# Attention maxima in tiles of 16 positions by 8 heads, scores begun in the turn of their maxima

### Which function is being tuned?

```python
x = x + attn(layernorm(x))          # x: (16, 512, 128) float32
x = x + ffn(layernorm(x))

# attn
latent = x @ Wc_down                            # 128 -> 64
q = (latent @ Wq_up).reshape(16, 512, 16, 8)
k, v = split(latent @ Wkv_up)                   # 8 channels each, shared by the heads
att = softmax(where(causal, einsum('bthd,bsd->bhts', q, k) * 8 ** -0.5, -inf))
y = einsum('bhts,bsd->bthd', att, v).reshape(16, 512, 128) @ Wc_proj

# ffn
x_int = clip(round(x / scale), -127, 127)
y = einsum('bsi,oi->bso', x_int * scale, ternary_weight - 1.0) + bias
```

### What was edited?

A tile of the maxima is now 16 positions by 8 heads, so a batch has two halves of 32 tiles. A tile's keys come from `k_max`, which holds, for each pair of 64-wide stretches, masked blocks before and behind the plain keys; one matmul covers the tile. The maxima of a half are split into three bf16 parts by GpSimd instead of VectorE, and three transfers a half put them on their rows; the selecting matmuls and the copy behind them are gone. `k_max` is filled by five transfers instead of the one of `k_mask`. The scores of batch `it-1` begin in slot 10 of turn `it`, and the projections of keys and queries move from slots 1 and 2 to slots 5 and 6; the key transfers are issued ahead of all query transfers. The first layer norm runs in the turn of its own batch, so turn -1 is gone.

```diff
-TQ = 8
+TQ = 16
+PAIR = 2 * TQ
+NPAIR = T // (2 * PAIR)
+PITCH = PAIR + T
-B_LATE = 2
-PV_LATE = B_LATE + 2
+B_FROM = 10
-STEPS = [(g, (2 * g, 2 * g + 1)) for g in range(16)] + [(i // 2, (i,)) for i in range(32, NTILE)]
+STEPS = [(p, g, tiles) for p in range(2)
+         for g, tiles in [(g, (2 * g, 2 * g + 1)) for g in range(8)] + [(i // 2, (i,)) for i in range(16, NTILE)]]
...
-        k_mask = [sb(f"k_mask{n}", [128, T], BF16) for n in range(RING)]
+        k_max = [sb(f"k_max{n}", [128, NPAIR, PITCH], BF16) for n in range(RING)]
...
+            def move_maxima(b, p, ring):
+                wait(sp, m_split, (2 * b + p + 1) * N_SPLIT)
+                for n in range(PARTS):
+                    sp.dma_start(q_rows[ring][R_M + n:R_M + n + 1, 8 * p:8 * p + 8, :].rearrange("o h t -> o (h t)"),
+                                 m_parts[:, p, n, :]).then_inc(m_moved[p], 16)
...
+                if b:
+                    move_maxima(it - 2, 1, (ring - 2) % RING)
+                    if c:
+                        wait(sp, aux_free, aux_use(it, "Cproj") + 1)
+                    sp.dma_start(xr[:, :, :], tokens(x[it - 2])).then_inc(xr_loaded, 16)
+                if q:
                     wait(sp, score_ready, (it - 2) * CHUNKS)
-                    move_queries(q1, 0, q1_done)
+                    apart(sp, it)
+                    wait(sp, max_ready, (it - 2) * NSTEP)
                     wait(sp, kf_done, it + 1)
                     sp.dma_start(k_rows[ring][0:KQ, :], kf[:, :]).then_inc(k_moved, 16)
-                    wait(sp, max_ready, (it - 2) * NSTEP)
-                    sp.dma_start(k_mask[ring][0:KQ, :], kf[:, :]).then_inc(k_moved, 16)
-                    move_queries(q2, 1, q2_done)
-                    move_queries(q3, 2, q3_done)
+                    sp.dma_start(k_max[ring][0:KQ, :, 0:PAIR],
+                                 kf[:, :].rearrange("p (n t) -> p n t", n=NPAIR)[:, :, 0:PAIR]).then_inc(k_moved, 16)
+                    for n in range(0, NPAIR, 2):
+                        width = 2 * PAIR * (n + 2)
+                        sp.dma_start(k_max[ring][0:KQ, n:n + 2, PAIR:PAIR + width],
+                                     kf[:, 0:width].rearrange("p (n t) -> p n t", n=1).broadcast_to([KQ, 2, width])).then_inc(k_moved, 16)
+                    move_queries(it, ring, q1, 0, q1_done)
+                if m:
+                    move_maxima(it - 1, 0, (ring - 1) % RING)
+                if q:
+                    move_queries(it, ring, q2, 1, q2_done)
+                    move_queries(it, ring, q3, 2, q3_done)
...
             def maxima(b, ring, place):
                 for k in PLACES[place]:
-                    g, tiles = STEPS[k]
+                    p, g, tiles = STEPS[k]
                     wait(pe, max_done, b * NSTEP + (k - 2))
                     if k == 0:
                         wait(pe, q_moved, (b + 1) * 16 * PARTS * PARTS)
-                        wait(pe, k_moved, (b + 1) * 32)
-                    width = GRP * (g + 1)
+                        wait(pe, k_moved, (b + 1) * 16 * N_K)
+                    width = PAIR * (g + 1)
+                    n64, second = divmod(g, 2)
+                    half = q_rows[ring][0:K_MAX, 8 * p:8 * p + 8, :].rearrange("k h t -> k (h t)")
                     for n, i in enumerate(tiles):
-                        q_tile = q_rows[ring][0:K_MAX].rearrange("p h a i -> p (h a i)")[:, i:H * T:NTILE]
-                        at = n * width
-                        if g:
-                            pe.matmul(max_ps[:, k % 3, at:at + width - GRP], q_tile,
-                                      k_rows[ring][0:K_MAX, 0:width - GRP], start=True, stop=True)
-                        s = pe.matmul(max_ps[:, k % 3, at + width - GRP:at + width], q_tile,
-                                      k_mask[ring][0:K_MAX, width - GRP:width], start=True, stop=True)
+                        s = pe.matmul(max_ps[:, k % 3, n * width:n * width + width], half[:, i:8 * T:NTILE],
+                                      k_max[ring][0:K_MAX, n64, PAIR * second:PAIR * second + width], start=True, stop=True)
...
-                    if slot == 1 and q:
+                    if slot == 5 and q:
                         aux_wait(it, "Qk")
...
-                    if slot == 2 and q:
+                    if slot == 6 and q:
                         aux_wait(it, "Qq")
...
-                    if slot == 10 and c:
+                    if slot == 9 and c:
                         wait(pe, xq_done, it - 2)
                         aux_wait(it, "Ctr")
...
-                    if slot == 0 and b:
-                        wait(pe, m_split, (it - 1) * 5)
-                        aux_wait(it, "Msel")
-                        for tl in range(TQ):
-                            for n in range(PARTS):
-                                s = pe.matmul(aux_ps[0:H * PARTS, NTILE * tl:NTILE * tl + NTILE],
-                                              select[:, tl, 32 - H * n:32 - H * n + H * PARTS], m_parts[:, n, :],
-                                              start=(n == 0), stop=(n == PARTS - 1))
-                        s.then_inc(aux_filled, 1)
...
+            def split_maxima(it, b, p):
+                at = (2 * b + p) * N_SPLIT
+                whole = neg_max[:, p, :]
+                wait(pool, max_done, b * NSTEP + HALF * (p + 1))
+                wait(pool, m_moved[p], b * 16 * PARTS)
+                apart(pool, it)
+                pool.tensor_scalar(m_parts[:, p, 0, :], whole, 1.0, 0.0, ALU.mult, ALU.add).then_inc(m_split, 1)
...
-                    if at == (9, 3) and c:
+                    if at == (7, 3) and c:
                         wait(dve, zb_done, it - 2)
...
```

More of the change, by code:

```diff
@@ L56 @@
 SLOTS = UNITS
-MAX_FROM, MAX_TO = 2, 46
-B_LATE = 2
-PV_LATE = B_LATE + 2
-STEPS = [(g, (2 * g, 2 * g + 1)) for g in range(16)] + [(i // 2, (i,)) for i in range(32, NTILE)]
+B_FROM = 10
+STEPS = [(p, g, tiles) for p in range(2)
+         for g, tiles in [(g, (2 * g, 2 * g + 1)) for g in range(8)] + [(i // 2, (i,)) for i in range(16, NTILE)]]
 NSTEP = len(STEPS)
+HALF = NSTEP // 2
 def step_places():
[L69 to L75, removed]
-    out = [[] for _ in range(4 * SLOTS)]
[L77 to L84, removed]
+    out = [[] for _ in range(4 * SLOTS)]
+    for half in range(2):
+        cost = [len(tiles) * PAIR * (g + 1) + 130 for _, g, tiles in STEPS[HALF * half:HALF * (half + 1)]]
+        at = 0
+        for k, c in enumerate(cost):
+            out[2 * SLOTS * half + int((at + c / 2) / sum(cost) * 2 * SLOTS)].append(HALF * half + k)
+            at += c
     return out
@@ L236, in program @@
         m_split = sem("m_split")
-        m_moved = sem("m_moved")
+        m_moved = [sem(f"m_moved{p}") for p in range(2)]
         score_ready = sem("score_ready")
@@ L303, in _, with move_queries @@
         def _(sp):
+            def move_maxima(b, p, ring):
[3 more added lines that the diff above has]
+                                 m_parts[:, p, n, :]).then_inc(m_moved[p], 16)
+            def move_queries(it, ring, part, a, done):
+                wait(sp, done, it + 1)
+                for g in range(PARTS):
+                    row = (a * PARTS + g) * D
+                    sp.dma_start(q_rows[ring][row:row + D], part[:, :]).then_inc(q_moved, 16)
@@ L304, in turn @@
             def turn(it, ring):
+                q, m, b, c = (on(it, s) for s in (has_q, has_m, has_b, has_c))
                 if on(it, has_next):
-                    wait(sp, xn_done, (it + 1) * NT)
+                    wait(sp, ln1_stats, (it + 1) * NT)
+                    wait(sp, xn_done, (it - 1) * NT)
+                    apart(sp, it)
                     sp.dma_start(xa[:, (ring + 1) % RING], tokens(x[it + 1])).then_inc(x_loaded, 16)
-                if on(it, has_b):
-                    wait(sp, aux_free, aux_use(it, "Msel") + 1)
-                    sp.dma_start(q_rows[(ring - 2) % RING][R_M:R_M + PARTS], m_rows[:, :]).then_inc(m_moved, 16)
@@ new lines, in turn @@
+                if isinstance(it, int) and it == 0:
+                    sp.wait_ge(pool_set, HOT_SET)
+                    for n in range(RING):
+                        sp.dma_start(q_rows[n][R_MASK:R_MASK + PAIR],
+                                     one_hot[:, :].rearrange("p (h t) -> p h t", h=1).broadcast_to([PAIR, H, T])).then_inc(hot_moved, 16)
+                    sp.wait_ge(pool_set, ABOVE_SET)
+                    for n in range(RING):
+                        sp.dma_start(k_max[n][R_MASK:R_MASK + PAIR], above[:, :, :]).then_inc(hot_moved, 16)
+                    sp.wait_ge(pool_set, POOL_SET)
+                    sp.wait_ge(hot_moved, 16 * N_HOT)
@@ L358, in _ @@
             pe.wait_ge(act_set, 1)
-            pe.matmul(aux_ps[:, 0:C], wdT_sb[:, :], wq_sb[:, :].rearrange("l (h d) -> l d h", d=D),
-                      start=True, stop=True)
+            for p in range(2):
```

(156 more changed lines are left out.)

287 lines of the change are left out of this document (91 added, 196 removed).

### What did one profiled run look like?

One profiled execution on the slowest core, in us unless ns is written; L12 is line 12 of the kernel. 1 busy time (PEld: TensorE's weight loads), 2 busy tenths in 40 slices (PEclk: granted clock), 3 DMA queues, 4 the chain that ended last, 5 costly groups with the idle time before them and its releaser, 6 DMA issues.

```text
span 786.7 us, 19461 instructions
## 1 busy us (share of the span) xinstructions
PE 685.3 (87%) x6182; PEld 447.6 (57%) x6182; DVE 524.9 (67%) x1325; ACT 436.8 (56%) x846; POOL 409.0 (52%) x604
## 2 busy tenths in 40 slices
PE   3169999999998999998999989899999999897862
PEld 1146666565765757665666757565666756563321
DVE  2058767778784778777577778668677767776122
ACT  3101667566564757665565747556665756565740
POOL 8120536556561756656374736546374736545453
PEclk9995999999996999999899999889999999999985
DMA  4534334232331524232241514223241514100010
GB/s 101 81 39 64 48 48 55 37 65 33 69 44 47 63 48 53 47 60 29 58 56 46 68 44 60 41 44 42 58 55 46 66 32 63 36 1 23 9 28 14
DMA packets 51707, 37.81 MB, mean 48 GB/s; under 512 B 3536, under 2 KB 51600, under 8 KB 51600
## 3 DMA queue, kind: packets, MB, share of 16 engines
q1 hardware_dynamic: 50528, 36.19, 30.1%
q10 hardware_dynamic: 1072, 0.27, 0.2%
HBM read 8.66 MB, written 4.19 MB: 16 GB/s over the span
## 4 chain that ended last, share of the span: by engine, by line
PE 72%; DVE 10%; issue 5%; DMA 4%; POOL 4%; ACT 2%; SPq 1%; DVEq 0%; POOLq 0%; ACTq 0%
PE max_ps L433 20%; PE pv_ps L408 19%; PE score_ps L382 7%; PE score_ps L385 5%; DVE neg_max L648 4%; PE max_ps L435 3%; PE score_ps L391 3%; PE aux_ps L465 2%; PE aux_ps L523 2%; PE aux_ps L489 2%; PE aux_ps L482 2%; DMA q_rows<-q 2%; PE aux_ps L418 2%; DVE xq L749 2%; DVE z_hi L746 2%
## 5 line engine op out<-in xcount | busy, mean ns | idle before, releaser
L648 DVE TENSOR_REDUCE neg_max<-max_ps 128x1 f32<-128x352 f32 (+31 forms) x768 | 374.8, 516 | 171.3 <-PE max_ps L435 165.6
L561 ACT ACTIVATE probs<-score_ps 128x512 f32<-128x512 f32 x640 | 349.4, 602 | 164.2 <-PE score_ps L382 124.9
L832 POOL TENSOR_SCALAR_AFFINE_SELECT probs<-probs 128x512 f32<-128x512 f32 x256 | 216.9, 860 | 293.1 <-ACT probs L561 292.0
L433 PE MATMUL max_ps<-k_rows,q_rows 96*128 96x16 bf16 (+30 forms) x992 | 284.6, 331 | 1.9 <-DVE neg_max L648 1.9
L433 PEld LDWEIGHTS max_ps<-k_rows,q_rows 96*128 96x128 bf16 x992 | 174.2, 182 | 116.3 <-DVE neg_max L648 69.6
L435 PEld LDWEIGHTS max_ps<-k_mask,q_rows 96*128 96x128 bf16 x1024 | 194.8, 203 | 37.1 <-DMA q_rows<-q 19.1
L435 PE MATMUL max_ps<-k_mask,q_rows 96*128 96x16 bf16 x1024 | 182.9, 191 | 20.5 <-DMA q_rows<-q 18.8
L408 PE MATMUL pv_ps<-probs,v_ones 128*32 128x512 f32 (+3 forms) x2048 | 186.8, 462 | 6.4 <-ACT y_raw L567 5.6
L382 PE MATMUL score_ps<-q_rows,k_rows 99*128 99x512 bf16 x256 | 87.9, 398 | 3.6 <-DMA q_rows<-m_rows 3.6
L385 PE MATMUL score_ps<-q_rows,k_rows 99*128 99x384 bf16 x256 | 79.6, 334 | 6.4 <-issue 4.2
L408 PEld LDWEIGHTS pv_ps<-probs,v_ones 128*32 128x32 f32 x2048 | 48.5, 111 | 58.6 <-issue 39.1
(11 more groups left out here) (94 smaller groups left out, 673.2 us busy)
## 6 DMA issues: line engine op xcount, KB each, us to landing
q_rows<-q SPq DMA_DIRECT2D x144, 128.0 KB
xa<-in_L_attn_x_dram SPq DMA_DIRECT2D x16, 256.0 KB, 3.1
xr<-in_L_attn_x_dram SPq DMA_DIRECT2D x32, 128.0 KB, 2.9
out_dram<-o_sb SPq DMA_DIRECT2D x32, 128.0 KB, 2.4
q_rows<-one_hot SPq DMA_DIRECT2D x3, 512.0 KB, 8.5
k_rows<-kf SPq DMA_DIRECT2D x16, 72.0 KB
k_mask<-kf SPq DMA_DIRECT2D x16, 72.0 KB
q_rows<-m_rows SPq DMA_DIRECT2D x16, 48.0 KB
```

What stands on the lines that cost most here:

```text
L433: pe.matmul(max_ps[:, k % 3, at:at + width - GRP], q_tile, k_rows[ring][0:K_MAX, 0:width - GRP], start=True, stop=True)
L561: act.activation(probs[kind][:, 512 * n:512 * n + 512], score_ps[:, (ring + chunk) % 3], ACT.Exp, scale=SCALE).then_inc(exp_done, 1)
L648: dve.tensor_reduce(neg_max[:, tiles[0]:tiles[0] + n], src, AX_X, ALU.max, negate=True).then_inc(max_done, 1)
L832: pool.affine_select(out=v, in_=v, compare_op=ALU.is_ge, fill=0.0, base=0, pattern=[[0, 4], [1, TQ], [TQ, 16]], channel_multiplier=-1).the ...
```

### What were the times without the change?

| what | before |
|---|---|
| time, median of 3 runs (lowest to highest) | 790.93 us (788.32 to 793.91) |
| the profiled execution: its span | 786.7 us |
| busy: TensorE, its weight loads, VectorE, ScalarE, GpSimd | 685.3, 447.6, 524.9, 436.8, 409.0 us |
| mean granted TensorE clock | 0.932 |
| maxima, wide matmul L433: count, busy, mean of one | 992, 284.6 us, 331 ns |
| maxima, masked 16-column matmul L435: the same | 1024, 182.9 us, 191 ns |
| maxima rows selected, L523: the same | 384, 16.4 us, 206 ns |
| reduction of the maxima on VectorE, L648: the same | 768, 374.8 us, 516 ns |
| first and last start of L433 | 45.5 and 719.4 us |
| DMA, queue of SyncE: packets, bytes, share of the 16 engines' span | 50528, 36.19 MB, 30.1% |

### What was predicted before the run?

It took a ring of landing, five slots, key chain and transfers to bound each turn at 51 us: 55 us to the first maxima, 15 turns (765), 38 for the last maxima and 47 for the rest give 905 us, range 845 to 960.

### Faster or slower?

New time over old: 1.262, so slower.

| what | before | after |
|---|---|---|
| time, median (lowest to highest) | 792.42 us (788.32 to 796.66) | 1000.62 us (993.86 to 1003.09) |
| ratio to before, 95% interval | | 1.262 (1.2573 to 1.2668) |
| profiled execution: time, span | span 786.7 us | 999.06 us, span 997.3 us |
| mean granted TensorE clock | 0.932 | 0.829 |
| first and last start of a maxima matmul | 45.5, 719.4 us | 55.2, 943.9 us |

The kernel is slower by 208 us. In the spans, 9.7 us of it lies ahead of the first maxima and 214.8 us between the first and the last of them; the end behind them is 13.9 us shorter. So the loss is in the steady turns.

A forecast was written before the change was run, and what follows sets the result against it.

The forecast's parts named there:

- A ring of landing, slots, key chain and transfers sets the turn: Steady turns: landing, five slots, key chain and transfers make each turn 51 us, against some 38 us of TensorE work.
- The key chain takes 7 us from the copy to the issue: From the key copy (384.22) to the issue of the keys (391.20): 7 us, reaching 25.5 us into the turn.
- Six slots in 18.5 us: Start of a turn: keys are projected about 18.5 us in, from traced slot times scaled to a 38 us turn.
- Nine query transfers at 60 GB/s: SyncE's queue after the keys: nine transfers of 128 KB take 19.7 us, ending at 50, about 51 with the landing.
- the forecast's other end: Transfers overlap better than 60 GB/s and land within the turn; TensorE's 38 us count, about 715 us; faster: chance 0.12.
- Six key transfers, ahead of the queries, cost 5 us of issue: Issue before the queries: six key transfers, five new at 0.8 us each, move the point from 25.5 to 30.5 us.
- The new tiles save TensorE time: TensorE: removed matmuls, fewer weight loads and a shorter xq wait leave about 38 us of work a turn.
- Over 10 us to spare before the change: Kernel before: the last six query transfers were issued by 398 and had over 10 us to spare.
- 55 us to the first maxima, 47 us behind the last turn's: Both ends of the run: 55 us until the first maxima (45.5 before), and 47 us for the rest.

The follow-up runs named there:

- both reorderings: The changed kernel with GpSimd making the key rows ahead of its other work and the first query part issued ahead of the keys; 863.95 us, ratio 1.0908.

### Why the prediction had the side right and the size wrong

The main cause of the measured outcome: the projections of keys and queries came four slots later, and 1.6 MB of transfers that follow them must land before the next turn can begin. Before, they landed with 9 us to spare; after, a steady turn lasts as long as that ring, 58 us instead of 44. With those transfers left out from batch 3 on, the changed kernel took 770.4 us instead of 1000.6; and with nothing but the late projections, the kernel before took 901.1 us instead of 793.2.

- *A ring of landing, slots, key chain and transfers sets the turn.* Right: the run without the transfers shows it, and so do those that shortened one link of the ring. I forecast 905 us (845 to 960) from a ring of 51 us; it measured 1000.6 us, with a ring of 58.2 in the mean of the steady turns. Of the 7.2 us between them, the key chain has 4.5, the query transfers 1.4, the slots 1.1 and the issue of the keys 0.2.
- *The key chain takes 7 us from the copy to the issue.* This is the step that failed: it measured 11.4 to 11.5 in every steady turn. I took the length from the kernel before, where the keys were made in a slot in which GpSimd had little else. In their new slot they stand behind the second half of the scaling, the rounding and the new splitting of the maxima, in an engine that works in order; in one turn VectorE had delivered at 518.6 us and GpSimd began at 526.4. With only these two operations put ahead of that work the chain took 6.0 us and the kernel 913.4 us instead of 1000.6. That is 5.4 us off the chain for 87 us off the time; by the same measure the 4.5 us that I had left out are worth some 70 us (an estimate from these two runs) of the 96 by which I was low, and they hung on an engine that is idle for half the span.
- *Six slots in 18.5 us, for TensorE then works at the pace of a 38 us turn.* It measured 19.6 us in the mean of the steady turns. Behind the stalls of the turn looked at, the granted clock was 0.50 to 0.56, and the first microseconds of the turn pay for it; the mean clock fell from 0.932 to 0.829. I had the stalls and left out what they do to the clock.
- *Nine query transfers at 60 GB/s, 19.7 us and one for landing.* It measured 21.9 us in the mean. The three maxima transfers sit between the queries; with them issued first, it took 20.4 us and the kernel 975.9 us. The rate itself held: 57 to 64 GB/s from 538 to 550 us, so the forecast's other end, that the transfers overlap better than that and land within the turn, did not come about.
- *Six key transfers, ahead of the queries, cost 5 us of issue.* Right: 5.2 us. (Four of them are new and not five, as the kernel before had two.) But this time need not be lost: with the first queries issued ahead of the keys the kernel took 926.5 us.
- *The new tiles save TensorE time.* Right, and roughly sized: 38 us of work a turn was forecast, and without the transfers a turn took 40.7 us in the mean, against 44.1 before.
- *Over 10 us to spare before the change.* It was 9: the DMA engines went idle at about 410 us, and the next maxima began at 419.3.
- *55 us to the first maxima, 47 us behind the last turn's.* 55.2 measured, and 53.4 behind the last maxima matmul. Both misses are small.

The Trainium skill, Perfetto Trace Analysis, section Identifying the Most-Contended Engine, says that the engine with the highest occupancy should be optimized first, with DMA judged by HBM utilization, and TensorE by the share of its peak arithmetic that it reaches and by how long it loads weights, not by its matmul time. In this trace that points away from the transfers: weight loads are at 35%, VectorE at 50% and GpSimd at 51%, and HBM moves 13 GB/s, and yet leaving SBUF-to-SBUF transfers out took 230 us off. It does point at GpSimd, but there the order of two operations was worth 87 us with the same busy time (504.4 us instead of 505.9).

The same page, section Optimization Strategy, advises to look at the gaps of the chosen engine and at which semaphore each of them waits for, and then to make those dependencies start sooner or end faster. Done for the largest gap of TensorE, 180.4 us for the maxima's transfers, it returned 25 us; the trace agrees with the advice only when the dependency is followed round the turn, where the latest transfer is that of the queries, and back to where that one started late.

### What carries over to other kernels?

When a change moves the start of a chain later in a turn, write down the ring: from the point that waits for the chain, through the slots ahead of it, every in-order engine it passes, and its transfers, back to that point; if the sum exceeds the turn, it is the new turn. Take each piece from the queue it will stand in, not from where it stood: the chain through the same two GpSimd operations took 7 us in one slot and 11.4 in another. Removing the wait that the profile names as the largest gains only what the next wait of the same ring leaves: here 25 us of 180; issue first what is ready first, so that transfers run while others are still being made or issued.

### What did the runs show of the hardware?

- SyncE's queue with almost only query transfers in it (1 KB runs, SBUF to SBUF, 8 rows of 16 KB each) moved 57 to 64 GB/s at a share of 0.56 to 0.65 of the DMA engines, in both kernels; with keys and queries in it together (both reorderings, 459 to 467 us) the share was 0.74 and the rate 80 and 115 GB/s.
- GpSimd's masking of the same 128x512 numbers took 1091 ns in the mean with runs of 8, and 860 ns with runs of 16.
- ScalarE's copy of 128x512 numbers from PSUM took 1014 ns in the median when it wrote every 16th place, and 580 ns when it wrote them side by side.
- TensorE's weight loads for the maxima took 146 ns in the median with 64 bytes from column to column; with 128 bytes they took 173 ns before the wide matmuls and 211 ns before the masked ones.
